# A graph network on one core: the gathered tiles of the relation layer added singly, in spans of eight nodes

### What is the reference?

```python
def relation_layer(h, src, dst, etype, norm, weight, w_comp, bias):   # 8 bases, 32 relations
    hsrc = h[src]
    coef = w_comp[etype]
    msg = 0
    for b in range(8):
        msg = msg + hsrc @ weight[b] * coef[:, b][:, None]
    msg = msg * norm
    return relu(segment_sum(msg, dst, num_segments=6250) + bias)

x = layernorm(x + L0(x, edge_index, edge_weight))
x = layernorm(x + relation_layer(x, src, dst, edge_type, edge_weight1, ...))
```

### What does the change do?

A gathered tile is no longer paired. Each has a first node of its own, a span of 8 nodes where the pair had 13, a place of 8 x 8 columns in PSUM and an addition of its own. All that is sized by PAIR and SPAN follows: the table of first nodes has 1,088 entries where it had 544; a half step has four additions where it had two. In the area of the class marks, used once long before the relation stage, five classes rather than four lie in the first part, and the second part is smaller, as is the arena.

```diff
-PAIR = 2
-SPAN = 13
+PAIR = 1
+SPAN = 8
...
-        arena = sb("arena", [P, 24640])
+        arena = sb("arena", [P, 24416])
...
-        MEMB_PARTS = [range(0, 4), range(4, CLASSES)]
-        MEMB = [h1_flat[:, 5024:5024 + 4 * REGION // 2].bitcast(BF16).rearrange("p (k t) -> p k t", t=REGION),
-                cut(23888, (CLASSES - 4) * REGION // 2).bitcast(BF16).rearrange("p (k t) -> p k t", t=REGION)]
+        MEMB_PARTS = [range(0, 5), range(5, CLASSES)]
+        MEMB = [h1_flat[:, 5024:5024 + 5 * REGION // 2].bitcast(BF16).rearrange("p (k t) -> p k t", t=REGION),
+                cut(23888, (CLASSES - 5) * REGION // 2).bitcast(BF16).rearrange("p (k t) -> p k t", t=REGION)]
```

### Where does the old version spend its time?

How to read it: one execution, slowest core, us unless ns; L and a number is a source line. 1 busy time by engine, 2 the same in 40 slices (tenths; PEclk the granted TensorE clock), 3 DMA queues, 4 the chain that set the end, 5 groups by cost and what they waited for, 6 DMA issues and landing times.

```text
span 3495.0 us, 53064 instructions
## 1 busy us (share of the span) xinstructions
PE 3253.7 (93%) x17181; PEld 2217.6 (63%) x17323; DVE 2451.3 (70%) x4752; ACT 1343.2 (38%) x3346; POOL 2352.1 (67%) x2636
## 2 busy tenths in 40 slices
PE   3999999999999999999999979999999999999996
PEld 2899999998554434454444436667666766676665
DVE  7999999998578757510220338787877878777785
ACT  5999999999000000000110123333333333233331
POOL 5888888888001887855556327777767777777775
PEclk6999999999999999999999989999999999999998
DMA  6677777777887999999999943333333333333332
GB/s 184 189 204 207 205 206 209 208 208 209 293 268 230 280 266 249 282 273 288 279 280 301 289 134 83 82 85 85 87 84 77 87 86 86 80 86 86 81 88 56
DMA packets 537244, 616.88 MB, mean 177 GB/s; under 512 B 79129, under 2 KB 465401, under 8 KB 536841
## 3 DMA queue, kind: packets, MB, share of 16 engines
q1 hardware_dynamic: 483335, 530.00, 52.2%
q0 software_dynamic: 53632, 83.43, 9.1%
HBM read 443.98 MB, written 169.24 MB: 175 GB/s over the span
## 4 chain that ended last, share of the span: by engine, by line
PE 61%; ACT 19%; DMA 7%; DVE 7%; issue 3%; POOL 2%; DVEq 0%; POOLq 0%; SPq 0%
PE PS L1254 24%; PE PS L1307 15%; ACT arena L869 12%; PE PS L1350 7%; ACT arena L885 6%; DMA arena<-adjacency 6%; PE PS L1333 5%; PE PS L1369 2%; PE PS L1142 2%; PE PS L1294 1%; PE PS L1342 1%; POOL arena L821 1%; DVE H L1800 1%; DVE arena L1792 1%; PE PS L1186 1%
## 5 line engine op out<-in xcount | busy, mean ns | idle before, releaser
L821 POOL DMA_INDIRECT arena<-x_table,rec x1088 | 1037.7, 954 | 385.4 <-issue 311.3
L799 POOL DMA_INDIRECT sorted_records<-arena x480 | 565.1, 1177 | 492.3 <-PE PS L1254 392.2
L1142 PE MATMUL PS<-arena 128*98 128x128 f32 x6272 | 763.6, 279 | 44.6 <-DVE arena L1546 12.0
L1142 PEld LDWEIGHTS PS<-arena 128*98 128x98 f32 x6272 | 710.7, 166 | 94.0 <-issue 50.1
L756 POOL TENSOR_SCALAR arena<-iota,H,arena 128x98 f32<-128x98 f32 x980 | 673.9, 701 | 93.3 <-PE PS L1142 90.8
L869 ACT ACTIVATE arena<-arena 128x98 f32<-128x98 f32 x1568 | 582.5, 685 | 11.7 <-DVE arena L1544 11.6
L1254 PE MATMUL PS<-arena,X 128*128 128x512 f32 (+1 forms) x1274 | 537.0, 575 | 37.3 <-DMA arena<-adjacency 37.2
L1307 PE MATMUL PS<-H,X 128*128 128x512 bf16 x1642 | 502.5, 382 | 46.3 <-DVE H L1800 39.0
L1254 PE MATMUL PS<-arena,H 128*128 128x512 f32 (+1 forms) x1274 | 529.8, 572 | 13.6 <-DMA arena<-adjacency 13.2
L885 ACT ACTIVATE arena<-PS 98x1024 f32<-98x1024 f32 x392 | 519.2, 1325 | 13.6 <-PE PS L1142 13.6
L1726 DVE TENSOR_TENSOR arena<-arena 128x1536 f32<-128x1536 f32 (+1 forms) x192 | 343.9, 1791 | 146.9 <-DMA arena<-adjacency 140.7
(11 more groups left out here) (263 smaller groups left out, 2930.2 us busy)
## 6 DMA issues: line engine op xcount, KB each, us to landing
arena<-adjacency SPq DMA_DIRECT2D x294, 768.0 KB, 6.9
adjacency<-arena SPq DMA_DIRECT2D x196, 784.0 KB
arena<-adjacency SPq DMA_DIRECT2D x98, 832.0 KB, 6.0
arena<-x_table,rec POOLq DMA_INDIRECT x1088
arena<-in_edge_type SPq DMA_DIRECT2D x540, 32.0 KB
XT<-sorted_source_rows SPq DMA_DIRECT2D x126, 128.0 KB
XT<-sorted_relations SPq DMA_DIRECT2D x504, 8.0 KB
sorted_records<-arena POOLq DMA_INDIRECT x480, 6.5
```

Source lines behind the costliest of these rows:

```text
L799: pool.indirect_dma_start(rec2_d, bass.IndirectOffsetOnAxis(ap=SLOT[:, t:t + 1], axis=0), R4[:, t, :], None).then_inc(s_scat, 16)
L821: pool.indirect_dma_start(G[:, step % HELD_STEPS * STEP_TILES + j, :], None, x1_d, bass.IndirectOffsetOnAxis(ap=SRC[:, t:t + 1], axis=0)). ...
L1142: last = nc.tensor.matmul(bank(2 * q + j // 4, P, j % 4 * P)[0:M1, :], S1[:, r, :], S2[:, r, :], start=True, stop=True)
```

### What were the times without the change?

| | before |
|---|---|
| median of runs | 3490.22 us |
| the profiled execution | 3496.78 us, span 3495.0 us |
| PE busy | 3253.7 us (93%), x17181 |
| PE weight loads busy | 2217.6 us (63%), x17323 |
| DVE busy | 2451.3 us (70%), x4752 |
| ACT busy | 1343.2 us (38%), x3346 |
| POOL busy | 2352.1 us (67%), x2636 |
| 2600 to 2900 us of the span: PE, DVE, POOL busy | 286.34, 235.18, 221.68 us |

### What did the forecast say?

The prediction took TensorE to bound the relation stage, at some 9.6 us a step. With 13 us of longer waits, 1 to 2 us of set-up and a longer tail, it summed 3490 + 15 = 3505 us, range 3486 to 3530.

### Did it help?

The kernel needs nearly the same time, 0.31% more.

| | before | changed |
|---|---|---|
| median of the executions on the first chip (range, number) | 3495.51 us (3488.9 to 3499.78, 14) | 3504.08 us (3498.94 to 3511.34, 13) |
| ratio, 95% interval | | 1.0031 [1.0022, 1.004] |
| the profiled execution | 3496.78 us, span 3495.0 us | 3506.37 us, span 3504.5 us |
| PE, DVE busy in the span | 3253.7, 2451.3 us | 3258.7, 2497.4 us |
| from the first gathered product to that of the 133rd step | 1359.6 us | 1368.7 us |

The kernel is slower by 0.31%, which is 10.8 us of 3495; the medians lie 8.6 us apart and the spans of the two traces 9.5 us. Nearly all of it lies in the relation stage: from the first product of the first step to the first product of the 133rd it is 9.1 us longer. Up to the first of these products the changed trace is 2.2 us shorter (2082.7 against 2084.9 us), so the longer set-up shows no cost.

What follows compares the result with a forecast made beforehand.

Steps and rivals of the forecast that it cites:

- the three outcomes forecast: Whole kernel: faster by over 0.3%, chance 0.08; within 0.3%, chance 0.37; slower by over 0.3%, chance 0.55.
- What the change takes from TensorE is worth nothing: Relation stage: cutting a gathered tile's product from 104 to 64 columns gains nothing, as the weight load sets the pace.
- VectorE's net 0.9 us a step: Relation stage: added chained additions, less savings on matrices and marks, give VectorE about 0.9 us a step more.
- It costs only where VectorE was held up, at 23 waits of TensorE: Relation stage: TensorE's waits for selection matrices grow by about 0.6 us at each of 23 places, 13 us.
- ScalarE's zeroing of the ring: Relation stage: claimed to hold VectorE up where TensorE waits; VectorE's waits 44.7 us, 24 times, and 26.7 us, 10 times.
- The set-up, 1 to 2 us, and the tail: Outside the relation stage's steps: set-up on twice as many heads costs 1 to 2 us; the tail has two more additions.
- The way to the other side: Relation stage: additions fit VectorE's waits, shorter matrices bring selection matrices forward, TensorE's 39.0 us of waits shrink a quarter: 3480 us.

### Why was the prediction right in time and half right in its sum?

The main cause of the measured outcome is VectorE's additional time: eight chained additions a step instead of four. It makes TensorE wait longer at the 23 places where VectorE is late with its selection matrices (45.4 us in place of 39.0), and TensorE runs at half its clock behind more of them (41 us in place of 20). With five reductions a step, which no other engine waits for, given to VectorE in the kernel before, and nothing else touched in the relation stage, the kernel was slower by 0.36% [0.19, 0.54]; the change itself measured 0.31% [0.22, 0.40]. With the number of additions doubled at the old width it was slower by 0.91%, with the width alone reduced (and the edges beyond it left out) faster by 0.36%.

The forecast was 3505 us, and 3504.08 us were measured. That close a hit is partly luck: the forecast growth was 15 us on a base of 3490 us, the median of three executions, and what came was 8.6 us on a base of 3495.51 us, the median of fourteen. Of the three outcomes forecast, the likeliest (0.55), slower by over 0.3%, is the one measured, but only just: 0.31%, with an interval that reaches down to 0.22%.

- **"What the change takes from TensorE is worth nothing": mis-sized.** The prediction took the weight load to set the pace at these widths. It does for seven of the eight product instructions of a half step: they start 0.11 us apart at 32, 64 and 104 columns alike. It does not behind the first of them: the second starts 89 ns later at 104 columns and 56 ns later at 64. The difference of 33 ns is what 40 columns take at the pace of the products of 336 columns, which start 283 ns apart (0.84 ns a column). It reaches the next product in one half of a step and is lost in the other, so the median step fell by 0.033 us, and 132 steps gave back 4.4 us. The Trainium skill, "TensorE: Matmul & The Clock Gate", section "LDWEIGHTS (loading the stationary operand)", gives a load's time by its own columns alone, 107 ns for 128 by its formula. The 0.11 us between the instructions that wait for a load agree.
- **VectorE's net 0.9 us a step: right in kind, a little high.** Its waits for the products fell from 165.2 to 85.7 us, those for the ring's zeroing from 71.4 to 66.5 us, and the stage has 9 us more: (79.5 + 4.9 + 9) / 136 = 0.7 us a step. In one place where VectorE has hardly any slack, from a half step's first addition to the last selection matrix before TensorE goes on, it needed 11.50 us in place of 10.46.
- **It costs only where VectorE was held up, at 23 waits of TensorE: right. 0.6 us each, 13 us: mis-sized.** The waits grew from 39.0 to 45.4 us, 0.28 us each. They grew by up to 1.4 us in some places and hardly at all in others; the longest, 3.99 us, measured 3.96 us after the change.
- **What holds VectorE up there: for the most part not what the prediction named.** It named ScalarE's zeroing of the ring. In the trace of before, VectorE waited for the zeroing 34 times at its wide additions, and behind only 10 of these did TensorE wait for a selection matrix within 20 us; behind 8 of the 10 a batch of normalisation lay between. 16 of TensorE's 23 waits, 27.0 of the 39.0 us, ended within 14 us behind a piece of the closing normalisation of finished nodes, which takes 42.4 us of VectorE in the stage (L1861 to L1877). These 16 grew to 32.2 us, which is 5.2 of the 6.4 us. No run took the normalisation away, so this is read from the order of events and not shown by an experiment.
- **What the sum left out: the clock.** The prediction priced a wait as idle time alone. Behind more of the waits TensorE ran at 1.2 GHz, 41 us of the stage in place of 20. In one step of the stage, 3.5 us at the lower clock went with 1.61 us more of busy time for the same products (11.31 against 9.70 us), so 20 us more cost about 9 us by this estimate (0.46 us for each). A second trace of the changed kernel had 34 us at the lower clock.

The terms as measured: +6.4 us of waits, about +9 us of clock, -4.4 us of narrower products; one other wait of TensorE, for which the profile shows no releaser, was 1.6 us shorter in this trace (1.03 us in place of 2.68). That is about 10 us, where the stretch from the first gathered product to the 133rd step grew by 9.1 us. With the same three prices, growth of the waits, 0.46 us for each us more at the lower clock, and 4.4 us back where the products are narrow, the sum for the second trace of the changed kernel is 8.0 us (measured 8.5). For the number doubled at the old width it is 30.7 us (30.7), for the reductions added 14.2 us (12.5), and for the width alone -14.5 us (-14.0). That the forecast of 13 us for the waits came near the total is luck: a term that was too large stood in for one that was missing, and the gain that was denied took the rest.

- **The set-up, 1 to 2 us, and the tail.** No cost of the set-up can be seen: the first product starts 2.2 us earlier in the changed trace. From the last product to the end it took 20.2 and 20.1 us in two traces of the changed kernel and 17.5 us before, but 19.0 us with only the class marks moved; so about 1 to 3 us may belong to it. That was not taken apart.
- **The way to the other side**, by which shorter matrices bring the selection matrices forward, did happen when only the width was reduced: the waits fell to 30.5 us and the stretch by 14.0 us. The four more additions outweighed it.

What stays open: which wait is followed by the lower clock in an execution. The two traces of the changed kernel agree on some places and differ on others. The Trainium skill, "TensorE: Matmul & The Clock Gate", section "Part 1: The HAM clock gate (the \"warmup\" mystery)", says of the warm-up at a kernel's start that the count of slow matmuls of one kernel differs from run to run. In the middle of this kernel the traces show the same, with 41 and 34 us at the lower clock for one kernel.

### What carries over to other kernels?

An engine with a fifth of its time free is not free of cost: look for the places where the bounding engine already waits for it, and price additional work there. Look at what the engine does just ahead of each such place, and not only at its own longest waits: here most of its waits for the zeroing were harmless, and most of the places that cost stood behind a batch of other work. Price such a wait twice, once as idle time and once as the lower clock that can follow it: here some 9 us beside 6.4 us. And when two sizes change together, as number and width did here, time each alone: a gain of 0.36% and a loss of 0.91% were hidden in a net 0.31%.

### What did the runs show of the hardware?

- A stretch of 1.7 us without a product was followed by 1.2 GHz in one execution of a kernel and not in another: in the same step, behind a wait of 1.69 us each time, the granted clock was 0.87 in one trace and 1.00 in the other, and TensorE was busy for 11.36 us against 9.56 us.
- The relation stage, which moves about 84 GB/s, was equally long on different chips: 1359.6 us, and 1359.7 us with only the class marks moved; 1368.7 and 1368.1 us with the change. What runs ahead of it was not: up to the first gathered product the trace with the marks moved is 70.2 us longer on its chip (2155.1 against 2084.9 us), nearly all of it later than the first 1100 us, where the kernel moves some 245 to 285 GB/s. The kernel before took 3567.48 us on that chip, 3495.51 on the first.
- Float32 products of 336 columns start 283 ns apart and bfloat16 products of 512 columns 216 ns apart. Where a weight load of 128 float32 columns stands between two products, they start 111 or 112 ns apart at 32, 64 and 104 columns.
- Small VectorE instructions cost more than was thought: 680 reductions of 128 columns took 275 ns each, where an addition of 104 columns took 259 ns; the estimate for the reductions had been 190 ns.
